# Gathering the source rows of an edge layer one stage earlier, and 16-bit masks for the running sums

**Profiler page.** The page is one execution under the profiler, slowest core; times in us unless marked ns, Lnnn a source line. Parts: engine busy times, 40 slices in busy tenths (PEclk is TensorE's granted clock), DMA queues, the critical chain, the costliest instruction groups (busy, mean ns, idle before and its releaser), DMA issues. The chain is left out here.

```text
span 6876.1 us, 104878 instructions
## 1 busy us (share of the span) xinstructions
PE 4438.8 (65%) x19614; PEld 2908.5 (42%) x19614; DVE 3951.5 (57%) x12722; ACT 3522.4 (51%) x8822; POOL 4259.0 (62%) x4323
## 2 busy tenths in 40 slices
PE   5768888888886777776887776554555555322222
PEld 2225566555663333333444443444444444222222
DVE  5667777777775666665555554666666344322222
ACT  6987887888885776775555553222222222111110
POOL 0005454555546777775777776775775776677777
PEclk9998988999887888887888887555555555555555
DMA  0003333333332333332444444665554899433332
GB/s 16 0 5 85 102 102 97 102 102 102 102 98 73 77 78 75 76 75 68 118 119 116 119 118 103 161 160 141 123 129 120 119 126 127 79 76 78 79 84 66
DMA packets 958039, 652.70 MB, mean 95 GB/s; under 512 B 730453, under 2 KB 834785, under 8 KB 957946
## 3 DMA queue, kind: packets, MB, share of 16 engines
q1 hardware_dynamic: 819962, 483.05, 25.0%
q0 software_dynamic: 137984, 168.67, 16.2%
HBM read 420.24 MB, written 232.62 MB: 95 GB/s over the span
## 5 line engine op out<-in xcount | busy, mean ns | idle before, releaser
L610 POOL DMA_INDIRECT got<-info_d,idx x784 | 776.8, 991 | 1258.6 <-issue 732.5
L610 POOL DMA_INDIRECT xs<-t,idx x1176 | 1110.8, 945 | 502.4 <-issue 347.7
L1031 PE MATMUL bank<-w,aggT 96*128 96x96 f32 (+1 forms) x3136 | 773.9, 428 | 470.5 <-DVE aggT L1293 470.4
L1024 PE MATMUL bank<-ident,msg 128*96 128x128 f32 (+1 forms) x1568 | 424.3, 426 | 991.3 <-ACT msg L848 819.7
L1031 PEld LDWEIGHTS bank<-w,aggT 96*128 96x128 f32 (+1 forms) x3136 | 703.5, 329 | 581.8 <-issue 500.7
L610 POOL DMA_INDIRECT xs<-c,idx x784 | 748.3, 954 | 314.9 <-issue 233.1
L848 ACT ACTIVATE msg<-xs,now 128x96 f32<-128x96 f32 x784 | 229.3, 363 | 1297.3 <-DMA xs<-c,idx 679.3
L1024 PEld LDWEIGHTS bank<-ident,msg 128*96 128x96 f32 (+1 forms) x1568 | 290.1, 218 | 1052.0 <-ACT msg L848 678.8
L1293 DVE TENSOR_TENSOR_SCAN aggT<-goes,aggT,bank 96x512 f32<-96x512 f32 (+1 forms) x490 | 621.2, 1268 | 135.0 <-DMA goes<-goes_d 63.1
L701 ACT ACTIVATE hd<-xd,nmr,rstd 128x96 f32<-128x96 f32 x1568 | 599.1, 454 | 27.0 <-DVE nmr L1182 27.0
L610 POOL DMA_INDIRECT xs<-in_x_dram,idx x392 | 473.3, 1207 | 173.9 <-issue 119.2
(11 more groups left out here) (189 smaller groups left out, 10722.2 us busy)
## 6 DMA issues: line engine op xcount, KB each, us to landing
goes<-goes_d SPq DMA_DIRECT2D x392, 256.0 KB
t<-xo SPq DMA_DIRECT2D x392, 192.0 KB, 3.5
t<-xn SPq DMA_DIRECT2D x294, 192.0 KB, 2.3
xd<-in_x_dram SPq DMA_DIRECT2D x196, 192.0 KB, 2.4
out_dram<-oo SPq DMA_DIRECT2D x196, 192.0 KB
goes<-goes_d SPq DMA_DIRECT2D x196, 192.0 KB
xd<-t SPq DMA_DIRECT2D x196, 192.0 KB, 4.0
c<-xn SPq DMA_DIRECT2D x196, 192.0 KB, 3.7
```

Of the source, the lines that this page charges most:

```text
L610: nc.gpsimd.indirect_dma_start(out=into, out_offset=None, in_=table, in_offset=bass.IndirectOffsetOnAxis(ap=indices, axis=0)).then_inc(don ...
L1024: ins = nc.tensor.transpose(bank[g.at(2)][0:m, c * P:(c + 1) * P], msg[:, g.at(2), c, 0:m], ident[:])
L1031: ins = nc.tensor.matmul(tok(bank[2 + g.at(2)], m)[:, c, :], aggT[0:m, g.at(3), c * P:(c + 1) * P], w2[:] if k == 0 else w3[:, k - 1, :], ...
```

**Old kernel.**

| what | value |
|---|---|
| median of 3 runs | 6881.36 us (6865.93 to 6893.16) |
| the profiled execution: its own time | 6877.96 us |
| the profiled execution: span | 6876.1 us |
| busy: TensorE / VectorE / ScalarE / GpSimd | 65% / 57% / 51% / 62% of the span |
| granted TensorE clock, mean | 0.733 of full speed |
| memory read and written | 420.24 MB and 232.62 MB |

**Task.**

```python
def layer0(x, src, dst, attr):                      # x is relu(layernorm(input))
    e = concat([x[src], attr])                      # 96 + 32 columns
    msg  = gelu(e @ mW1 + mb1) @ mW2 + mb2
    gate = sigmoid(gelu(e @ gW1 + gb1) @ gW2 + gb2)
    agg  = segment_sum(msg * gate, dst, N)
    upd  = gelu(concat([x, agg]) @ uW1 + ub1) @ uW2 + ub2
    return layernorm(x + upd) * ln_g + ln_b
# layer1: relu MLP over concat([x[src], x[dst]]), times edge_attr_96, summed by dst, then an MLP
# layer2: mean over dst of x[src] @ W + b
# layer3: three graph convolutions, normalised by source and destination degree
```

**Modification.** In the dense stage GpSimd also gathers the source rows of two tiles of 128 edges per group, with the row numbers that it has there already, into `xs`; SyncE's queue stores them, in the order of the edges, into a new buffer in memory, `x_src`. In e0 the source rows are loaded from `x_src` as one plain transfer per group, and GpSimd gathers only the destination rows. The masks `goes` are 16-bit floats instead of 32-bit ones, in the fast memory and in the buffer that they are loaded from; a scratch tile that shared their space moves elsewhere.

```diff
-        goes_d = dram("goes_d", (E_PAD,))
+        goes_d = dram("goes_d", (E_PAD,), F16)
+        x_src = dram("x_src", (E_PAD, D))
-        goes = sb("goes", [P, 3, GE])
+        goes = sb("goes", [P, 3, GE], F16)
...
# SyncE, dense stage
                 if g.c % GT == 0:
                     need(sp, dn["got"][half(g)], freed(g, 6, 2 * GI * GT))
                     sp.sem_inc(sp_turn, 1)
+                    for i in range(GT):
+                        was = g.shift(i)
+                        need(sp, dn["xs"][was.at(6)], freed(was, 6, GI))
+                        sp.sem_inc(sp_turn, 1)
                     idx_columns(dn, g, NG, GI, slice(0, 2))
...
-            pipelined(sp, NG, [(info_idx, 0), (dense_load, 1), (info_keep, 6), (dense_store_x1, 8), (dense_store_x2, 11)])
+            def x_src_store(g):
+                need(sp, dn["xs"][g.at(6)], landed(g, 6, GI))
+                sp.sem_inc(sp_turn, 1)
+                sp.dma_start(x_src[bass.ds(g.j * GI * P, GI * P), :].rearrange("(c p) d -> p c d", p=P),
+                             xs[:, g.at(6), 0:GI, :]).then_inc(dn["c_out"][g.at(6)].sem, 16)
+
+            pipelined(sp, NG, [(info_idx, 0), (dense_load, 1), (x_src_store, 5), (info_keep, 6), (dense_store_x1, 8), (dense_store_x2, 11)])
...
# SyncE, e0
-                pipelined(sp, EG, [(gather_idx(ph, planes), 0), (edge_load, 3), (goes_load, 5), (edge_store, done)])
+                def xs_load(g):
+                    need(sp, ph["norm_s"], g.j - 5)
+                    sp.sem_inc(sp_turn, 1)
+                    sp.dma_start(xs[:, g.at(6), :, :], edge_view(x_src, g.j * GE)).then_inc(ph["x_in"][g.at(6)].sem, 16)
+
+                pipelined(sp, EG, [(gather_idx(ph, planes), 0)] + ([(xs_load, 1)] if ph is e0 else []) + [(edge_load, 3), (goes_load, 5), (edge_store, done)])
...
# GpSimd, dense stage (info_gather)
+                need(pool, dn["c_out"][g.at(6)], freed(g, 6))
+                pool.sem_inc(pool_turn, 1)
+                for c in range(GI):
+                    gather(xs[:, g.at(6), c, :], a["x"][:, :], idx[:, half(g), 0, col + c:col + c + 1], dn["xs"][g.at(6)])
...
# GpSimd, edge stages (edge_gather)
-                    for c in range(G):
-                        gather(xs[:, g.at(6), c, :], t[:, :], idx[:, half(g), 0, col + c:col + c + 1], ph["xs"][g.at(6)])
+                    for c in range(G if ph is e1 else 0):
+                        gather(xs[:, g.at(6), c, :], t[:, :], idx[:, half(g), 0, col + c:col + c + 1], ph["xs"][g.at(6)])
...
# VectorE, e0 (edge_moments)
-                    need(dve, ph["xs"][g.at(6)], landed(g, 6, G))
+                    if first:
+                        need(dve, ph["x_in"][g.at(6)], landed(g, 6))
+                    else:
+                        need(dve, ph["xs"][g.at(6)], landed(g, 6, G))
```

More of the change, by code:

```diff
@@ L167, in build @@
         st_p = sb("st_p", [P, ET], I32)
-        st_goes = sb("st_goes", [P, ET])
+        st_goes = sb("st_goes", [P, ET], F16)
         edge_pad = sb("edge_pad", [1, 2], I32)
@@ L216, in build @@
         msg = sb("msg", [P, 2, G, D + 1])
-        goes = sb("goes", [P, 3, GE])
-        iota_lo_i = goes[:, 0:2, :].rearrange("p s e -> p (s e)")[:, 0:LO].bitcast(I32)
+        goes = sb("goes", [P, 3, GE], F16)
         tanh_g = sb("tanh_g", [D, 2, GE])
@@ L230, in build @@
         degi, cum = (xn[0:HI, :, :, :].rearrange("p s c d -> p (s c d)")[:, i * LO:(i + 1) * LO] for i in range(2))
+        iota_lo_i = hd[:].rearrange("p s c d -> p (s c d)")[:, 1024:1024 + LO].bitcast(I32)
         has, home = (b[0:HI, :, :, :].rearrange("p s c d -> p (s c d)")[:, 0:LO] for b in (xo, oo))
@@ L300, in build @@
                    dict(x_in=(6, 1, 1), x1_out=(6, 1, 1), x2_out=(3, 1, 1), o_out=(3, 1, 1), idx_in=(2, 1, GT),
-                        got=(2, 2 * GI * GT, GT), kept=(2, 1, GT)))
+                        got=(2, 2 * GI * GT, GT), kept=(2, 1, GT), xs=(6, GI, 1), c_out=(6, 1, 1)))
         dn["root"] = Count(sem("root_dn"))
@@ L306, in build @@
                             tok_g=1, tok=1, gate=1, msg=1, agg=1, z=1, g=1, u=1, y=1, my=1, norm_y=1, yx=1, xb=1, xr=1),
-                   edge_slots)
+                   {name: edge_slots[name] for name in edge_slots if name != "xs"} | dict(x_in=(6, 1, 1)))
         more("attr", (EG - 1) % 3, 16)
@@ L467, in load @@
                             was = g.shift(i)
-                            need(sp, ph["xs"][was.at(6)], freed(was, 6, G))
-                            sp.sem_inc(sp_turn, 1)
+                            if "xs" in ph:
+                                need(sp, ph["xs"][was.at(6)], freed(was, 6, G))
+                                sp.sem_inc(sp_turn, 1)
                             if "xd" in ph:
@@ L510, in edge_store @@
                     sp.dma_start(edge_view(t, g.j * GE), xo[:, g.at(3), :, :]).then_inc(ph["x_out"][g.at(3)].sem, 16)
-                pipelined(sp, EG, [(gather_idx(ph, planes), 0), (edge_load, 3), (goes_load, 5), (edge_store, done)])
+                def xs_load(g):
+                    need(sp, ph["norm_s"], g.j - 5)
+                    sp.sem_inc(sp_turn, 1)
+                    sp.dma_start(xs[:, g.at(6), :, :], edge_view(x_src, g.j * GE)).then_inc(ph["x_in"][g.at(6)].sem, 16)
+                pipelined(sp, EG, [(gather_idx(ph, planes), 0)] + ([(xs_load, 1)] if ph is e0 else []) + [(edge_load, 3), (goes_load, 5), (edge_store, done)])
             sp.wait_ge(goes_out, 16)
-            edge_phase(e0, t1, slice(0, 2), 11)
+            for s in range(6):
+                need(sp, dn["c_out"][s], ended(NG, 6, s))
+            edge_phase(e0, t1, slice(1, 2), 11)
             for s in range(3):
@@ L647, in edge_gather @@
                     pool.sem_inc(pool_turn, 1)
+                    for c in range(G if ph is e1 else 0):
+                        gather(xs[:, g.at(6), c, :], t[:, :], idx[:, half(g), 0, col + c:col + c + 1], ph["xs"][g.at(6)])
+                    which = 1 if ph is e1 else 0
                     for c in range(G):
-                        gather(xs[:, g.at(6), c, :], t[:, :], idx[:, half(g), 0, col + c:col + c + 1], ph["xs"][g.at(6)])
-                    for c in range(G):
-                        gather(xd[:, g.at(6), c, :], t[:, :], idx[:, half(g), 1, col + c:col + c + 1], ph["xd"][g.at(6)])
+                        gather(xd[:, g.at(6), c, :], t[:, :], idx[:, half(g), which, col + c:col + c + 1], ph["xd"][g.at(6)])
                 pipelined(pool, EG, [(edge_gather, 0)])
```

**Outcome.** New time over old: 0.9511, so faster.

The changed kernel takes 6543.82 us (median of 4 runs, 6539.06 to 6550.11) against 6881.18 us: ratio 0.9511, 95% interval 0.949 to 0.9532, or 337 us less. The profiled execution took 6550.11 us, with a span of 6548.3 us.

The account below looks back on a forecast made before the run. The prediction took GpSimd's gathers to bound the first edge layer before, TensorE and ScalarE after; 6881 - 137 (edge groups) + 40 (dense stage) - 20 (masks) gave about 6765 us, range 6670 to 6845.

Parts of the forecast that it names:

- the pacing engine: First edge layer: GpSimd's gathers set the pace, 11.3 us per group, never waiting, while VectorE's statistics wait 210.2 us for rows.
- The step that failed: First edge layer: with GpSimd no longer the limit, a group takes 9.9 us (9.5 to 10.5), saving 137 us.
- The dense stage: Dense stage: two more gathers per group add 0.2 us to each of 196 groups, 40 us in all.
- The mechanism: Dense stage: the 276.2 us wait for copies is absorbed, as it exists only because GpSimd runs ahead.
- The rival: Dense stage: the wait for copies stays on top, 2.7 us more per group, 520 us, kernel about 7280; slower given 0.07.
- The masks: Later layers: halved mask bytes leave transfers to the gathers, a guessed 20 us less; no gain in the first edge layer.

**Why the prediction was right about the way and wrong about the size.**

**The main cause of the measured outcome.** In the first edge layer GpSimd's work of issuing eight gathers per group of 512 edges set the pace, 11.3 us per group in the middle of the layer. With four of them done in the dense stage the layer runs at 8.0 us per group, and takes 820.0 us instead of 1142.2. These 322 us are nearly the whole gain of 337. With four gathers per group added again, into buffers that nobody reads, the layer went back to 1143.4 us and the kernel to 6886.21 us beside 6890.54 for the kernel before. So it was the number of gathers that GpSimd issues, and not how the rows arrive, that cost the time. Of the 11.3 us some 10.0 were eight plain gathers at 1.25 us and 1.26 were gathers held up while VectorE worked. The prediction named the pacing engine rightly: GpSimd never waited in that layer, and VectorE's statistics waited for its rows.

**The step that failed** was what an edge group costs once GpSimd is out of the way. The prediction took the busy shares that TensorE and ScalarE reach in the dense stage, 84% and 83%, as the ceiling of the edge layer too, and so put 9.9 us on a group and 137 us on the saving. Measured were 8.0 us and 322 us; that one term is 185 us of the 211 us by which the sum, 117 us less, missed the difference of 328 us between the two profiled executions. Two things were wrong in it:

- The share of another stage was no ceiling. In the edge layer after the change ScalarE is busy 480.05 of 500 us, 96%, VectorE 89% and TensorE 91%. ScalarE's work alone, 7.9 us per group by the trace before and 7.7 after, was the better estimate of the pace. With two of ScalarE's four update normalisations per group left out the layer fell to 793.1 us, about 7.75 us per group, with three engines at 92 to 93%: ScalarE was the longest of three nearly equal engines, not a sole limit.
- TensorE's 8.8 us of work per group were not a fixed quantity. They were measured at a mean granted clock of 0.86, which lies between the two levels of 1.2 and 2.4 GHz, in a layer where TensorE waited up to 3.7 us at a time for ScalarE's rows. The matmuls right behind that wait took 912 ns each, and matmuls of the same 512 columns later in the group 592. After the change the granted clock in the layer is 1.00, the first fell to 631 ns, the others stayed at 593, and TensorE works 7.3 us per group. With the four gathers added back the clock was 0.86 again, the same matmuls took 911 ns and TensorE 8.7 us: the lower clock came with the waiting for GpSimd's gathers. The Trainium skill has a rule to this ("TensorE: Matmul & The Clock Gate", part 1, What's actually happening): "the default state is throttled, and activity releases the throttle"; these rows agree, 0.86 with the waits and 1.00 without.

**The dense stage** was forecast to grow by 40 us and grew by 13.5 us to the first gather of the edge layer. The mechanism was right: GpSimd had waited 276.2 of 800 us for copies of earlier results, and this wait fell to 17.6 us as the two added gathers took its place. The rival, that the wait would stay on top and the kernel end at 7280 us, did not happen. In the middle of the stage a group went from 7.77 to 7.94 us, close to the 0.2 us that the prediction counted (0.17 x 196 = 33 us). The stage grew by less, as the pause between GpSimd's last gather in it and its first in the edge layer shrank from 54.7 to 41.2 us. The size is also not much above what differs by itself: six kernels with this same dense stage reached the edge layer 2 to 17 us later than the kernel before. GpSimd is now occupied for 782.6 of 800 us, which leaves 0.17 us per group, while a gather takes 1.27 with its issue; a third gather per group would lengthen the stage (an estimate, not run).

**The masks** were guessed at 20 us. Changed alone they gave a ratio of 0.9974 (0.9962 to 0.9985), some 18 us, with 70.6 MB less read from memory. That the guess came near is luck: it was to come from quicker gathers in the later layers, and in the profile of that run no later layer is as much as 1 us shorter (the third convolution took 571.5 us instead of 568.4). The running sum itself takes 1273 ns with either width. Put back to 32 bits in the changed kernel they cost 44 us by the ratio, in the third convolution; but a longer allocation for the 16-bit masks, with the same bytes moved, also lengthened that stage in its profile, from 549.5 to 589.4 us. The changed kernel had the shortest third convolution of all eight kernels, so the 18.9 us that it gained there aren't shown to be the masks' doing either. How much of the 44 us is the masks' width and how much the place of the buffers is not settled; the main cause does not hang on it, as the first edge layer took 821.3 us with the 32-bit masks.

**The second edge layer** was not changed and stayed the same (1009.4 and 1007.5 us). GpSimd paces it as well: it issues eight gathers per group there without a wait, at 10.0 us per group, eight times 1.25. The change left that as it was.

**What to carry to other kernels.**

When one engine paces a stage without a wait, estimate the stage after the relief by the work of the next engine in that stage itself, and don't take busy shares reached elsewhere as a ceiling (here the pace came out at 8.0 us, for 7.7 us of work). TensorE's busy time at a mean granted clock between the two levels can contain the price of the waiting and shrink with it (here from 8.7 to 7.3 us per group). Work of a pacing engine can be moved into an earlier stage where that engine waits for something that runs in its own rhythm: such a wait is room, up to the stage's pace (here GpSimd's work per dense group rose from 5.1 to 7.8 us, and the group's time only from 7.77 to 7.94). To show that an engine's count of instructions sets a pace, give it the same instructions again with results that nobody reads.

**What the runs showed of the hardware that was not expected.**

A gather can be held up by VectorE. In the kernel before some gathers of the first edge layer took 2.75 us instead of 0.94 and ended with a run of VectorE instructions that read all their inputs from SBUF, the main on-chip memory: `xo`, the running sum and `xn`, each with two inputs, and `var` with one (0.38 us there, 0.16 us where no gather was held). The holds made 1.26 us per group. Between 2400 and 2700 us all 38 gathers under way during the running sum took over 1.0 us, and the 176 others at most 0.95. In the kernel after, GpSimd starts its four gathers right behind that run (it waits for `xn`), is done before the next, and its gathers are 943 ns on the mean. The second edge layer's running sum takes one input from the matmul banks; 35 gathers under way during it between 3300 and 3500 us took at most 0.95 us. With two gathers added in the first edge layer the holds were back and decided the pace (8.6 us per group where plain gathers need 7.5).

The Trainium skill has a rule for this ("SBUF — State Buffer", Who interferes with whom): VectorE and GpSimd share a pair of ports, taken as an exclusive lock for a whole instruction, and a VectorE instruction with two inputs in SBUF contends with a GpSimd instruction that reads SBUF. The trace agrees in that the two-input instructions held the gather: its plain 0.94 us would have been over at 3150.27, before `var` began at 3151.69. A gather reads its row numbers from a tile in SBUF (`idx`). The same section of the Trainium skill infers that a `tensor_tensor` with both inputs in SBUF doesn't hold up the making of descriptors. Here the measurement says otherwise: in the dense stage of the kernel before a gather that started at 1206.35 us took 1.21 us beside a single such instruction (`xn<-xn,rows`, 1206.19 to 1206.74), with only statistics behind it. Not every such overlap holds a gather, though. The gather before it, at 1205.10, took 0.94 us beside two of these instructions, and so did 27 gathers of the first edge layer beside `yx` alone. What decides is open.

The third convolution took between 549.5 and 604.8 us in eight kernels that differ there only in the masks' width, in the place of buffers, or in nothing at all, while the convolutions before and behind it repeated within 4 us. Its DMA engines were busy 91 to 98% of the time in windows over its middle. What makes the difference is open.
